# Two attention blocks with two expert layers: head layouts and negated maxima brought by transfers inside SBUF instead of by selecting products

**Profile.** How to read it: one execution, slowest core, us unless ns; L and a number is a source line. 1 busy time by engine, 2 the same in 40 slices (tenths; PEclk the granted TensorE clock), 3 DMA queues, 4 the chain that set the end, 5 groups by cost and what they waited for, 6 DMA issues and landing times.

```text
span 322.0 us, 7478 instructions
## 1 busy us (share of the span) xinstructions
PE 283.1 (88%) x2845; PEld 206.7 (64%) x2845; DVE 227.6 (71%) x641; ACT 175.3 (54%) x360; POOL 104.8 (33%) x109
## 2 busy tenths in 40 slices
PE   4698985877989978999999999776999999889994
PEld 4655654746767535565656665554666999569993
DVE  4779777898595397928397264879589996896532
ACT  3573843443767726473717766234943669536561
POOL 5940749393731030000001000113123665242541
PEclk9999998597999999999999999999999999999998
DMA  7700352433210000000000000000004020050121
GB/s 238 285 2 1 100 190 56 149 97 102 98 41 2 0 2 0 2 1 3 2 0 2 2 0 3 0 3 0 2 0 185 16 100 2 3 196 2 66 70 33
DMA packets 6635, 16.54 MB, mean 51 GB/s; under 512 B 709, under 2 KB 3017, under 8 KB 6601
## 3 DMA queue, kind: packets, MB, share of 16 engines
q1 hardware_dynamic: 6600, 16.08, 14.4%
HBM read 10.83 MB, written 0.52 MB: 35 GB/s over the span
## 4 chain that ended last, share of the span: by engine, by line
PE 63%; DVE 23%; POOL 5%; ACT 4%; issue 4%; DMA 1%; POOLq 0%; SPq 0%; DVEq 0%; ACTq 0%
PE ps L801 7%; PE ps L803 6%; PE ps L802 6%; PE ps L1037 5%; PE ps L984 4%; DVE MX L1405 3%; PE ps L955 3%; PE ps L953 3%; PE ps L956 2%; PE ps L1099 2%; PE ps L943 2%; PE ps L862 2%; PE ps L1129 2%; PE ps L863 2%; PE ps L975 2%
## 5 line engine op out<-in xcount | busy, mean ns | idle before, releaser
L1405 DVE TENSOR_REDUCE MX<-ps 128x8 f32<-128x512 f32 (+2 forms) x80 | 49.7, 681 | 13.4 <-PE ps L904 8.7
L1187 ACT ACTIVATE room<-ps 128x384 f32<-128x384 f32 (+1 forms) x96 | 46.2, 537 | 23.4 <-PE ps L956 15.3
L750 POOL TENSOR_SCALAR rstd<-mv 128x4 f32<-128x4 f32 x14 | 3.8, 272 | 132.4 <-DVE mv L1363 132.4
L664 POOL TENSOR_TENSOR room<-room 128x512 f16<-128x512 f32 x28 | 32.8, 1177 | 39.2 <-ACT room L1231 39.1
L773 POOL TENSOR_TENSOR wl<-wraw,wh 128x512 f16<-128x512 f32 (+1 forms) x30 | 35.8, 1222 | 29.0 <-DVE wh L1296 29.0
L812 PE MATMUL ps<-cst 128*128 128x128 f32 x142 | 25.6, 317 | 5.1 <-DMA cst<-in_const 4.1
L812 PEld LDWEIGHTS ps<-cst 128*128 128x128 f32 x142 | 21.6, 222 | 8.2 <-DMA cst<-in_const 4.1
L1037 PE MATMUL ps<-wd,room 128*128 128x128 f32 x144 | 21.4, 300 | 5.9 <-DVE room L1565 5.9
L1578 DVE TENSOR_TENSOR room<-ps,hr 128x512 f32<-128x512 f32 x28 | 19.1, 686 | 10.1 <-ACT hr L1225 8.8
L1037 PEld LDWEIGHTS ps<-wd,room 128*128 128x128 f32 x144 | 19.9, 210 | 8.8 <-DVE room L1565 7.8
L1231 ACT CAST room<-room 128x512 f16<-128x512 f32 x28 | 17.1, 617 | 11.7 <-DVE room L1578 11.7
(11 more groups left out here) (238 smaller groups left out, 836.0 us busy)
## 6 DMA issues: line engine op xcount, KB each, us to landing
wraw<-in_weights SPq DMA_DIRECT2D x8, 768.0 KB, 4.2
wraw<-wh SPq DMA_DIRECT2D x6, 384.0 KB, 2.9
wraw<-wl SPq DMA_DIRECT2D x6, 384.0 KB, 3.6
wraw<-in_weights SPq DMA_DIRECT2D x2, 576.0 KB, 6.9
rowb<-in_rows SPq DMA_DIRECT2D x1, 708.0 KB, 4.8
wd<-in_down SPq DMA_DIRECT2D x1, 576.0 KB, 6.9
X<-in_x SPq DMA_DIRECT2D x2, 256.0 KB, 4.2
picks<-in_spread SPq DMA_DIRECT2D x1, 512.0 KB, 5.3
```

The costliest lines, as they stand in the source:

```text
L664: return engine.tensor_tensor(hlo[:, g, k % NPV, :], hh[:, g, k % 2, :], hhi[:, g, k % NPV, :], ALU.subtract)
L1187: nc.scalar.activation(probabilities(a, b, u), src[:, 0:width], ACT.Exp, scale=SCALE[a]).then_inc(pr_ready, 1)
L1405: nc.vector.tensor_reduce(o, src[:].rearrange("p (h k) -> p h k", h=heads), AX_X, ALU.max).then_inc(max_read, 1)
```

**Timings so far.**

| what | value |
|---|---|
| median of 3 runs | 325.46 us (325.41 to 325.58) |
| profiled execution, device time | 324.06 us |
| its span in the trace | 322.0 us |
| PE busy | 283.1 us, 88% |
| DVE busy | 227.6 us, 71% |
| ACT busy | 175.3 us, 54% |
| POOL busy | 104.8 us, 33% |
| chain that ended last | PE 63%, DVE 23%, POOL 5%, ACT 4% |

**Reference program.**

```
layer 0:  h  = x + attn(LN(x), ctx, 16 heads of 8, softmax over 64 context rows)
          h += moe2(LN(h))        # top 2 of 8 experts, relu^2, plus a shared expert
layer 1:  y  = LN(h)
          a  = LN(y + relu(causal_attn(y, y) @ Wo1 + bo1))       # 256 keys, 16 heads
          c  = LN(2 * relu(attn(a, ctx) @ Wo2 + bo2))            # 64 context rows
          o  = LN(y + b3 + relu(c @ Wf + bf))
          out = o + experts(LN(o))   # one of 8 by a router, SiLU gate, plus a shared expert
softmax:  exp(scale * (q.k - max_k q.k)), normalised by its own row sum
```

**Change tried.** Stacked operands and maxima are no longer made by products; SP copies rows from one place of SBUF to another.

- **`stack`** is one step per operand on SP: three transfers of 128 rows (`high` twice, `low` once; for queries the slots' rows are high, high, low). For this the columns of the weights are permuted on the host (`places`) and a slot's 32 rows are interleaved: row 4i + 0, 1, 2 are the three parts, row 4i + 3 is spare. The products 862/863 and the copies 1161 are gone. The two high transfers wait for ACT's half, the low one for DVE's.
- **Maxima in the spare rows.** Spare rows of the keys hold -4096 and 1 (from `fill`), those of the queries zeros while maxima are made, and then the maxima in two fp16 parts, divided by 4096 and the rest. `negmax` has an SP stage: one transfer of 32 rows of 512 B from `MT` to `QS`. The products 946 and 955 are gone; what is left of a causal score step is lines 974 to 976, of a context one lines 967 to 969.
- **`clear`** (new, on SP) brings zeros back to the spare rows, once the last scores of the attention before have been made: for q1 and q2 of each group; for `KS` it writes the keys' constants.
- **Natural keys k1** now lie in `xs`, so `nat q1` no longer waits for the stack of k1.
- **DVE's `negmax`** is four small instructions instead of two.
- **The planner** has SP as a fifth engine with `load`, `stack`, `clear`, `negmax`, `slots` and `fetch`; a transfer holds SP for its cost and lands a `FLIGHT` later. `max` of a batch no longer waits in the plan for the `negmax` of the batch before. Costs of some steps and all numbers of `PRESSING` differ, so every engine's order is new.
- Fillers: 92 products of line 850 in place of 71 of line 812.

The diff, cut to its core:

```diff
-LOAD = 5.0
+FLIGHT = {"load": 4.3, "stack": 2.3, "clear": 2.0, "negmax": 2.0, "fetch": 3.6, "slots": 3.0}
+LEVEL = 4096.0
...
-    k0 = chain([("kblocks", 0, 0)], chain([("stack", "k0", 0, j) for j in range(2)], chain([("nat", "k0", 0)], ctx, bias)))
+    k0 = chain([("kblocks", 0, 0)], chain([("stack", "k0", 0)], chain([("nat", "k0", 0)], ctx, bias)))
...
+        if name != "q0":
+            chain([("clear", name, g)], ("up0", g, E0 - 1, 0) if name == "k1" else ("scores", int(name[1]) - 1, 2 * g + 1,
+                                                                                  LAST[int(name[1]) - 1]))
+            first += (("clear", name, g),)
+        return chain([("stack", name, g)], chain([("nat", name, g)], *first))
...
-            before = [chain([("max", a, b, u) for u in range(12 if a == 1 else 4)] + [("negmax", a, b)], *before)]
+            before = [chain([("max", a, b, u) for u in range(12 if a == 1 else 4)], *before)]
+            chain([("negmax", a, b)], *before, *[("negmax", a, b - 1)] * (b % 2))
...
     if k == "stack":
-        return [("pe", .48), ("act", .6)]
+        return [("sp", 1.5)]
...
-            "negmax": [("dve", .6), ("pe", .3), ("act", .4)], "o_take": [("act", .62)], "out_norm": [("pe", .5), ("dve", .78)],
+            "negmax": [("dve", .5), ("pe", .2), ("act", .37), ("sp", .5)], "load": [("sp", .35)], "clear": [("sp", .5)],
...
+                elif kind == "stack":
+                    _, name, g = e
+                    (high, low), (to, landed) = natural(name, g), stacked(name, g)
+                    if name == "k2":
+                        sp.wait_ge(kb_ready, nth[("kblocks", 0, 0)])
+                    sp.wait_ge(nat_high, nth[("nat", name, g)])
+                    twice, once = ((0, 1), 2) if name[0] == "q" else ((0, 2), 1)
+                    for third in twice:
+                        sp.dma_start(to[third:P:4], high).then_inc(landed, 16)
+                    sp.wait_ge(nat_ready, nth[("nat", name, g)])
+                    sp.dma_start(to[once:P:4], low).then_inc(landed, 16)
...
+                elif kind == "negmax":
+                    _, a, b = e
+                    sp.wait_ge(negT_ready, n)
+                    q0 = (b % 2) * S
+                    sp.dma_start(QS[3:P:16, b // 2, :, q0:q0 + S], MT[0:2 * H, b, :]).then_inc(in_max[b], 16)
...
-                        nc.tensor.matmul(to, picks[:, which_, 0, quad, :], high, start=True, stop=False)
-                        mm = nc.tensor.matmul(to, picks[:, which_, 1, quad, :], low, start=False, stop=True)
...
                     if u == 0:
-                        pe.wait_ge(negT_ready, nth[("negmax", a, b)])
-                        pe.wait_ge(masks1_ready if a == 1 else masks0_ready, 1)
+                        pe.wait_ge(in_max[b], 16 * (a + 1))
+                        pe.wait_ge(masks1_ready, 1)
...
-                        nc.tensor.matmul(o[:, 0:S + P], headsel[:, u:u + 1].broadcast_to([P, P]), mt, **kw)
```

More of the change, by code:

```diff
@@ L150, in experts1 @@
         gate = chain([("gate1", g), ("rank", g)], turned)
-        spots = chain([("onehot", g)], gate, ("spread", G - 1), *[("back", 0, CH + TILES - 1)] * g)
+        spots = chain([("onehot", g)], gate, ("slots",), *[("back", 0, CH + TILES - 1)] * g)
         for j in range(3):
             for kind in ("sort_high", "sort_low"):
-                chain([(kind, g, j)], spots, ("xsplit", g))
+                chain([(kind, g, j)], spots, ("xsplit", g), ("stack", "k1", G - 1))
         chain([("spill", g)], gate, *[("spill", 0)] * g)
+        for i in range(SPILL):
+            n = SPILL * g + i
+            chain([("fetch", g, i)], ("spill", g), ("split_low", PIECES - 1, 2), *[("fetch", (n - 1) // SPILL, (n - 1) % SPILL)] * (n > 0))
         if g:
@@ L296, in banks_of @@
         return 2
-    return int(e[0] in ("max", "scores", "up0", "ctx", "vctx", "nat", "stack", "turn", "square", "v1", "negmax", "gate0", "gate1",
+    return int(e[0] in ("max", "scores", "up0", "ctx", "vctx", "nat", "turn", "square", "v1", "negmax", "gate0", "gate1",
                         "spread", "rank", "sort_high", "sort_low", "spots", "downr", "out_norm"))
@@ L336, in longest @@
         if e not in todo:
-            whole, widest = sum(d + HOP for _, d in stages[e]), max(d for _, d in stages[e])
+            whole, widest = sum(d + HOP for _, d in stages[e]) + FLIGHT.get(e[0], 0.0), max(d for _, d in stages[e])
             todo[e] = max([longest(s) + (widest if e[0] == s[0] else whole)
@@ L391, in schedule @@
             if all(k in end for k in needed):
-                t = max([clock[engine], can[e], fetched] + [end[k] for k in needed])
+                t = max([clock[engine], can[e]] + [end[k] for k in needed])
                 starts.append((t + (TABLE_LOAD if engine == "act" and other_table(e) else 0.0), e, s))
@@ L437, in order, with build @@
     return (E1 - 1 + n) % E1
-def build(nc, x, ctx, const, weights, down0, qkbias, rows, gates, places, spread, out):
+def build(nc, x, ctx, const, weights, down0, qkbias, rows, gates, places, fill, out):
     orders, _, bank, idle = schedule()
-    engines = ("pe", "act", "dve", "pool")
+    engines = ("pe", "act", "dve", "pool", "sp")
     nth = {}
@@ L927, in _ @@
                     take(bank[e][0], negT_ready, n)
[L928 to L929 removed]
+                    for t in range(2):
+                        mm = nc.tensor.matmul(o[0:2 * H, t * P:(t + 1) * P], MP[:, e[2] // 2, t, :], identb[:], start=True, stop=True)
                     mm.then_inc(neg_mm, 1)
@@ L1648, in _pack @@
         weights.append(w1[:, order(n)])
-    spread = np.zeros((P, 2, 2, QUADS, P), np.float16)
-    for row in range(P):
-        head, d = divmod(row, D)
-        for which, slots in enumerate((((0, 1), (2,)), ((0, 2), (1,)))):
-            for part in range(2):
-                for s in slots[part]:
-                    spread[row, which, part, head // 4, SLOT * (head % 4) + D * s + d] = 1.0
+    fill = np.zeros((2, P // QUADS, QUADS * GT), np.float16)
+    fill[1, 0::D], fill[1, D // 2::D] = -LEVEL, 1.0
     return {
```

241 lines of the change are left out of this document (118 added, 123 removed).

**Effect.** Change in run time: -5.0%.

The changed kernel takes 309.19 us as a median of 4 runs (308.26 to 309.65), the kernel before 325.52 (325.41 to 325.78): a ratio of 0.9496, 95% interval 0.9481 to 0.9511, or 16.3 us less. The profiled executions are 309.25 and 324.06 us, their spans 307.5 and 322.0. The forecast was 314 (305 to 322).

The account below looks back on a forecast made before the run. PE was taken as the bound (283.1 of 322.0 us busy). Savings of 3.9, 15.8 and 0.5 us less hop waits of 1.5, 2.5, 1.5, 2, 0.5 and 0.5 gave -11.7: 312.4 profiled, 314 as a median, range 305 to 322.

Parts of the forecast that it names:

- PE's work: Products removed where PE is full: -3.9 us at 75 to 112, -15.8 at 112 to 191; -0.5 at 200 to 250.
- Landing and issue: New SP transfers: issue 0.46 us, landing 2.3 for a stack, 2.0 to 2.3 for maxima; bounds 1.5 and 3.6.
- Hops as waits: Waits for transfers: causal batches +1.5 and +2.5, attention 2 +1.5, group 1's q2 +2, x3 +0.5, keys of attention 2 +0.5.
- The hops hide almost wholly: Rival 1: the other group has work for PE at each hop, so hop terms sit at lower bounds: 306 us; chance 0.13.
- 22 to 45 us: Attention 0: 3.5 us of PE saved on line 946, but maxima and the last hop eat it: 0, at best -2.
- The causal stretch: Sign: first to last causal score step (126 to 191 us before) 10 to 14 us shorter, PE still over 90% busy.
- Up to `x3`: Attention 2's start +1.5, group 1's q2 +2, x3 +0.5; sign: x3's transpose 10 to 13 us earlier, time after unchanged.
- The clock: Sign: PE's granted clock outside 54 to 80 us stays at 1.00.
- half eaten by the clock: Rival 2: PE's clock also falls at 112 to 131 us and the norms, costing 5 to 6: 319.5; 0.19 with rival 4.
- Rival 4: DVE or banks limit right under PE in the causal stretch, about half of 15.8 comes back: 320; 0.19 with rival 2.
- Rival 3: Transfers take far longer than the 128 KB rows say; at 5 us and half covered, 327.5; chance 0.09 (326 and more).
- What goes: List of PE work removed: stacking 13.8 and 1.8 us, maxima in the scores 10.2 and 7.0, together 32.8.

Follow-up runs that it names:

- the old numbers: Changed kernel planned with the planner's table of pressures of the kernel before, 0 for the four kinds it lacks: 315.76 us (313.74 to 318.35).
- after: The changed kernel itself in its profiled execution, compared with the kernel before: 309.25 us, span 307.5.
- product_back: Changed kernel with one product of 384 columns put back at the head of each of the 64 causal score steps: 319.01 us (317.71 to 323.04).
- fill_none: Changed kernel without its 184 filler products: 312.85 us (310.33 to 318.35).
- hop_twice: Changed kernel with each transfer of the maxima made twice, the second waiting for the first: 314.9 us (313.07 to 318.27).
- scores_first: Changed kernel with five causal score steps of each group's first batch ahead of its second batch's 12 max steps: 312.96 us (311.35 to 315.46).

**Why the prediction was right.**

The sum gave -11.7 us against a profiled -14.8, and a median of 314 for one of 309.2. What the runs show of the 14.5 us of span is -19.2 for PE's work, +3.7 for what came in and +1.0 in the start; the sum had -20.2 and +8.5. Its first half is right in the mechanism. Its second half is a sum of waits that did not come, and what did cost something is another thing: that the total is near is in part luck. By its own steps:

- **PE's work: right.** The sum took 10.2 us for the 64 products of line 955 and 9.6 for the stacks where PE was full (3.9 + 5.2 + 0.5, the 0.4 of line 946 in places aside), together 19.8. Put back they cost 9.5 and 8.2 alone and 19.2 together. The distances of the chain were the right price; by the groups' means the product alone would have been 20.9.
- **Landing and issue: a term counted twice.** A stack's transfer landed in 2.0 to 2.2 us as a median where 2.3 was taken, one of the maxima in 1.8 where 2.0 to 2.3 was. But this holds the issue (0.60, where 0.46 was taken), and the sum added the issue to it: 2.8 and 2.6 us for what took 2.1 and 1.8.
- **Hops as waits: the mechanism failed.** The sum booked 1.5 + 2.5 in the causal batches, 1.5 at attention 2, 2 at group 1's `q2`, 0.5 at `x3` and 0.5 at `k2`: 8.5. With the maxima's transfers left out 0.5 us came back, with those of the stacks nothing. PE waited 0.95 us once ahead of line 967 and at most 0.3 at a time ahead of 974, where 1 to 3 us at a few places were foretold, and DVE at lines 1359 and 1361 for no transfer. What "The hops hide almost wholly" said of them is what happened, and its 306 is 3.2 us from the median, the forecast's 314 is 4.8. DVE's copy of `k2`'s keys didn't wait: it took 1.69 us at 90.32 after 2.98 before.
- **But what hides them isn't free.** With nearly equal work on PE the changed kernel is 3.7 us slower than before, and it would be 10.6 with the old numbers if the two add (3.7 + 6.9), which no run shows. The sum's 8.5 lies between the two, but it was a sum of waits for hops, and knew nothing of an order that costs or wins. That the order of the expert stretches might count was named under what would make the forecast wrong, with the other sign.
- **22 to 45 us, put at 0 with -2 at best:** the transpose of attention 0's output came at 41.14 - 21.84 = 19.3 us after the first `max` step before and at 20.9 to 22.4 now. The 32 products of line 946 went, and the scores moved behind the `max` steps of the later batches; which of the two kernels' differences makes it later was not tried. By `x2` of group 1 the changed kernel is ahead all the same.
- **The causal stretch:** from first to last score step it is 64.3 us before and 52.4 after, 11.9 less, within the 10 to 14 foretold, but for a mixed reason: 12 `max` steps of the first group's second batch now stand ahead of it. From `x2` of group 1 to the last score it is 7.4 us less, and the rest of what PE was spared lies in the column before. The foretold 90% of PE holds (49.37 of 53).
- **Up to `x3`:** 0.9 us longer where the sum had 3.5; and the transpose came 12.2 us earlier, within the foretold 10 to 13. The time behind it should have stayed and is 2.3 us shorter, of which 1.6 by the numbers.
- **The clock:** outside 54 to 80 us it was to stay at 1.00, and it falls at 29 to 37. The rival "half eaten by the clock" is real as a mechanism, but not at the places it named: a fall costs 3.1 us behind `x3`, where PE is full, at most 0.8 ahead of it, and 1.5 in attention 0, of which nothing is left at `x2`. In the run of after none fell on such a place.
- **Rival 4, another limit right under PE,** is refuted by product_back: the full price. **Rival 3, slow transfers,** by the landing.
- **A slip:** 64 x 0.22 is 14.1 and not 13.8. It is in "What goes" alone and not in the sum.

What stays open: what carries the 3.7 us. The hops are 0.5 of them and the fillers, by estimate, as much (236 more records cost 2.8 us, so the 42 that the change adds some 0.5). For the rest the new order is what remains, by exclusion and not by a run; by column it sits in the causal part and ahead of `x3`. That the twelve `negmax` steps are longer on DVE is a part that was not tried.

**What to carry to other kernels.**

When work goes from a full engine to a transfer, price the engine by the distances between instructions in the chain; and ask of the transfer not how long it lasts, but which independent work stands ahead of its reader: here two bare hops cost 2.0 us, covered ones 0.5 all twelve. The order that covers may have a price of its own, here by exclusion some 3 us, and leaving the transfers out doesn't give that back. A wait of 1 us beside a longer chain is worth nothing, and a fall of the clock costs where PE is full. Read variants from an event behind the noisy part of the program on; here the start alone moved profiled times by up to 8 us. And compare the clock stretch by stretch before a difference is put down to an edit.

**What the runs showed of the hardware.**

- The same two DVE copies (128x512, f16) took 0.50, 1.56, 3.30 or 7.00 us in all by what POOL did beside them. The held copy ends 0.14 or 0.15 us after a POOL instruction's end, and not always at the first such end; the kernel's order of two short steps decides whether they meet. Before the change they did not meet. The Trainium skill (Advanced Engine Details and Errata, VectorE Performance Modes) says that GpSimd's instructions and VectorE's two-port modes block each other; the rows agree as to the place, and it gives no size.
- PE's granted clock falls to 0.50 for 3 to 8 us in most places, and for 17 to 18 in fill_none. Ahead of such falls PE had 0.83 of 3 us of work (64 to 67 us of after), 0.78 (208 to 211 of hop_twice) or 1.17 (216 to 219 of scores_first). It differs between executions of kernels that don't differ up to there: after 1.89 us of work in 26 to 29 us the clock fell in after, after 1.82 it stayed at 1.00 in product_back. So that part of a result is chance.
- 128 KB in 128 rows between partitions of SBUF landed in 2.0 to 2.1 us as a median (at most 4.1), no slower than 128 KB from or to memory, and 16 KB in 32 rows in 1.8. These count from the start of the issue, with which SP was busy for 0.60 us each time.
